# GpSimd's order of work in the prologue: w2 table before beta, diagonals last

## The diff under test

GpSimd's instructions after `centred4` are put in another order. The eight copies into `w2_wide` come before the wait for the taps instead of after `scale4`. `beta` and `scale4` follow, then the last two instructions for `bias4`, and the four diagonals come last. No instruction is added or taken away, and no other engine's program changes.

```diff
             then(nc.gpsimd.tensor_tensor(centred4, par[:, O_B:O_B + KC], par[:, O_M4:O_M4 + KC], ALU.subtract), 2)
 
+            for n, (e, k) in enumerate((e, k) for e in range(2) for k in range(KC)):
+                half = slice(e * CIN, (e + 1) * CIN)
+                at = 2 * (2 * k + e)
+                dst = w2_wide[half, k * P:(k + 1) * P].rearrange("p (g j) -> p g j", g=GROUPS)
+                nc.gpsimd.tensor_copy(dst[:, :, at:at + 2], w2_dense[half, k]).then_inc(tables, 1)
+                pool.wait_ge(tables, 4 + n)
+
             pool.wait_ge(taps_ready, 1)
             then(nc.gpsimd.tensor_tensor(after_bn2, dw_centred, scale2, ALU.mult))
...
             then(nc.gpsimd.tensor_tensor(scale4, par[:, O_G4:O_G4 + KC], inv4, ALU.mult))
-            for n, (e, k) in enumerate((e, k) for e in range(2) for k in range(KC)):
-                half = slice(e * CIN, (e + 1) * CIN)
-                at = 2 * (2 * k + e)
-                dst = w2_wide[half, k * P:(k + 1) * P].rearrange("p (g j) -> p g j", g=GROUPS)
-                nc.gpsimd.tensor_copy(dst[:, :, at:at + 2], w2_dense[half, k]).then_inc(tables, 1)
-                pool.wait_ge(tables, 4 + n)
+            then(nc.gpsimd.tensor_tensor(centred4, centred4, scale4, ALU.mult))
+            nc.gpsimd.tensor_tensor(bias4, centred4, par[:, O_B4:O_B4 + KC], ALU.add).then_inc(bias4_ready, 1)
             for k in range(KC):
                 nc.gpsimd.tensor_scalar(diagonal[:, k], ident, scale4[:, k:k + 1], None, ALU.mult)\
                     .then_inc(diagonal_ready, 1)
-            then(nc.gpsimd.tensor_tensor(centred4, centred4, scale4, ALU.mult))
-            nc.gpsimd.tensor_tensor(bias4, centred4, par[:, O_B4:O_B4 + KC], ALU.add).then_inc(bias4_ready, 1)
```

## What the kernel has to compute

```python
def bn(x, gamma, beta, mean, var):
    return gamma * (x - mean) * jax.lax.rsqrt(var + 1e-3) + beta

h = group_conv1x1(x, w1, b1)                     # 8 groups, 512 -> 128 channels
h = jax.nn.relu(bn(h, bn1_g, bn1_b, bn1_m, bn1_v))
h = channel_shuffle(h, 8)
h = bn(depthwise3x3(h, dw_w, dw_b), bn2_g, bn2_b, bn2_m, bn2_v)
h = bn(h, bn3_g, bn3_b, bn3_m, bn3_v)
h = bn(group_conv1x1(h, w2, b2), bn4_g, bn4_b, bn4_m, bn4_v)   # 128 -> 512
return jax.nn.relu(x + h)
```

## Baseline

| what | value |
|---|---|
| measured time, median | 158.17 us |
| the profiled execution's own time | 158.4 us |
| its span on the slowest core | 156.6 us |
| spans of the 8 cores | 153.8 to 156.6 us |
| VectorE busy | 132.4 us (85%) |
| TensorE busy | 132.2 us (84%) |
| ScalarE busy | 127.0 us (81%) |
| GpSimd busy | 10.4 us (7%) |
| transfers | 51.61 MB, 329 GB/s |

### Profiler output for the unedited kernel

One profiled execution on the slowest core, in us unless ns is written; L12 is line 12 of the kernel. 1 busy time (PEld: TensorE's weight loads), 2 busy tenths in 40 slices (PEclk: granted clock), 3 DMA queues, 4 the chain that ended last, 5 costly groups with the idle time before them and its releaser, 6 DMA issues.

```text
span 156.6 us, 1731 instructions; the slowest of 8 cores (153.8 to 156.6 us)
## 1 busy us (share of the span) xinstructions
PE 132.2 (84%) x528; PEld 54.9 (35%) x528; DVE 132.4 (85%) x172; ACT 127.0 (81%) x172; POOL 10.4 (7%) x30
## 2 busy tenths in 40 slices
PE   6252929989999999999999999999999695999950
PEld 2000312333343444343443443434434252554310
DVE  0067939599999999999999999999999999999150
ACT  3023073799999999999999999999999997799920
POOL 4028920000000000000000000000000000000000
PEclk9999995799999999999999999999999998799999
DMA  4999999999999999999999999999999988789995
GB/s 90 256 312 330 301 304 336 349 352 317 352 332 317 356 340 352 337 340 327 343 368 412 352 338 352 349 351 343 350 346 340 342 319 337 288 359 343 358 373 216
DMA packets 7353, 51.61 MB, mean 329 GB/s; under 512 B 816, under 2 KB 944, under 8 KB 5552
## 3 DMA queue, kind: packets, MB, share of 16 engines
q1 hardware_dynamic: 7200, 51.38, 95.2%
q10 hardware_dynamic: 144, 0.12, 0.3%
HBM read 25.81 MB, written 25.69 MB: 329 GB/s over the span
## 4 chain that ended last, share of the span: by engine, by line
DVE 38%; PE 19%; issue 15%; ACT 14%; POOL 5%; DMA 4%; POOLq 0%; DVEq 0%; ACTq 0%
DVE s_sb L420 33%; PE ps L490 16%; ACT ps L344 7%; DMA const_sb<-consts 4%; PE ps L477 4%; ACT x_sb L350 3%; POOL x_sb L297 2%; DVE s_sb L408 2%; POOL x_sb L300 2%; ACT r_sb L323 2%; ACT s_sb L334 1%; ACT w_sb L314 0%; DVE x_sb L456 0%; DVE newton L390 0%; DVE newton L389 0%
## 5 line engine op out<-in xcount | busy, mean ns | idle before, releaser
L420 DVE SCALAR_TENSOR_TENSOR s_sb<-r_sb,const_sb,s_sb 128x770 f32<-128x770 f32 (+7 forms) x144 | 123.7, 922 | 5.5 <-ACT r_sb L323 2.6
L490 PE MATMUL ps<-s_sb,w_sb 128*128 128x392 f32 x256 | 99.9, 526 | 9.4 <-DVE s_sb L420 3.2
L344 ACT ACTIVATE ps<-x_sb,work_sb 128x784 f32<-128x784 f32 (+1 forms) x72 | 69.1, 961 | 6.2 <-POOL work_sb L303 6.2
L490 PEld LDWEIGHTS ps<-s_sb,w_sb 128*128 128x128 f32 x256 | 45.6, 195 | 63.9 <-ACT ps L344 23.9
L350 ACT ACTIVATE x_sb<-ps 128x784 f32<-128x784 f32 (+1 forms) x68 | 57.0, 882 | 3.7 <-PE ps L490 3.6
L477 PE MATMUL ps<-x_sb,const_sb 128*32 128x392 f32 x256 | 28.8, 567 | 8.0 <-DMA x_sb<-x 5.2
L323 ACT ACTIVATE r_sb<-ps,work_sb 128x784 f32<-128x784 f32 (+1 forms) x18 | 18.6, 1031 | 6.2 <-PE ps L477 3.7
L477 PEld LDWEIGHTS ps<-x_sb,const_sb 128*32 128x32 f32 x256 | 6.9, 117 | 27.1 <-issue 15.5
L334 ACT ACTIVATE s_sb<-r_sb,work_sb,const_sb 128x784 f32<-128x784 f32 (+1 forms) x11 | 11.9, 1082 | 0.1
L380 DVE TENSOR_SCALAR sq_in<-const_sb 128x7 f32<-128x7 f32 x1 | 0.2, 172 | 7.7 <-DMA const_sb<-consts 7.7
L408 DVE TENSOR_SCALAR s_sb<-r_sb,const_sb,work_sb 128x784 f32<-128x784 f32 (+1 forms) x7 | 4.4, 625 | 1.5 <-POOL work_sb L289 1.5
(11 more groups left out here) (29 smaller groups left out, 6.5 us busy)
## 6 DMA issues: line engine op xcount, KB each, us to landing
out<-x_sb SPq DMA_DIRECT2D x32, 784.0 KB, 9.0
x_sb<-x SPq DMA_DIRECT2D x14, 1568.0 KB, 41.4
x_sb<-x SPq DMA_DIRECT2D x4, 784.0 KB, 29.4
const_sb<-consts ACTq DMA_DIRECT2D x1, 117.5 KB, 6.9
```

The costliest lines, as they stand in the source:

```text
L344: nc.scalar.activation(pair(t), by_bank(on_chip(c, k, k + 1)), ACT.Identity, bias=bias4[:, k:k + 1]).then_inc(seeded, 1)
L420: nc.vector.scalar_tensor_tensor(dst, rows(r_rows(lo + dr, hi + dr), dc), tap_column(dr, dc), dst, ALU.mult, ALU.add).then_inc(done, 1)
L490: last = nc.tensor.matmul(bank(t, h), w2_sb[:, k * P:(k + 1) * P], s_rows(top, top + HALF_ROWS), start=False, stop=True, skip_group_check= ...
```

## Timing with the edit

Run time stayed within half a per cent, down by 0.24%.

The changed kernel took 157.78 us (median of 18 runs, 157.27 to 158.44) beside 158.18 us (157.62 to 158.77) for the kernel before in the same comparison: a ratio of 0.9976, 95% interval 0.9964 to 0.9987, or 0.4 us faster. The profiled execution of the changed kernel took 157.62 us, with spans of 153.9 to 155.9 us.

What follows compares the result with a forecast made beforehand. ScalarE and VectorE, nearly full from 20 to 150 us, were taken as the bound. VectorE's 1.98 us plus about 0.4, less beta's delay, made 1.7: 158.17 - 1.7 = 156.5 us, range 155.6 to 157.8.

Steps and rivals of the forecast that it cites:

- the transfers have room for an earlier finish: Near the end: the queue of stores still waits 9.0 us for ScalarE, so an earlier computation can shorten the time.
- The gain of the computation: VectorE's net gain at the start, paid at the end: 1.1 to 2.2 us, entered in the sum as 1.7.
- the wait of 1.98 us: VectorE idles 1.98 us for the third chunk's relu before its next tap; the change was to save it.
- some 0.4 of the next one: About 0.4 us of VectorE's wait for the following centre, counted as a further gain.
- nearly full from 20 us on: ScalarE and VectorE are both nearly full from 20 to 150 us, so waits at the start are paid at the end.
- w2 and conv2 move up: Diagonals done by about 18 us, in time for TensorE, so scaled w2 and first conv2 come earlier; no size given.
- the lower clock: Strongest way to the other side: beta 2.5 us late and an idler TensorE at its lower clock longer, ending at 158.8 us.
- The price of beta: At the start: GpSimd's early copies end near 11.1 us and make beta 0.1 to 0.7 us late, lessening VectorE's gain.
- The one copy of 0.20 us: One GpSimd copy, taken as beside an idle VectorE, against some 0.5 us for the others; about 0.35 each expected after.
- the seed: ScalarE's first seed, which idles 6.24 us for bias4; with bias4 at 13 to 14 us it goes ahead of 18.86.
- the third relu: ScalarE's relu of the third chunk, behind the seed: starts at about 18.9 us instead of 21.05, 2.1 earlier.

## Afterwards

### Why the prediction was right in its direction and wrong in its size

- **The main cause: the computation did end earlier, but the kernel's end is set by the transfers.** The last VectorE instruction came 4.2 us earlier (151.0 to 146.8 us, average of the cores), the time only 0.4 us (158.18 to 157.78). With 5.6 MB of the 51.4 MB of a core's traffic left out of both orders, the new one was 3.7 us faster than the old one (157.86 to 154.14). With all bytes and the computation delayed again by 2.0 us, the time rose by some 0.4 us (0 to 0.8, judged by the ratios of two comparisons).
- **The step that failed** was that the queue of stores waited 9.0 us for ScalarE near the end, "so the transfers have room for an earlier finish". Idle time of a queue was read as spare bandwidth. The transfers make a pause good: behind the pause that each core has near 128 us, core 0's stores ran at 372 to 397 GB/s, with 342 to 354 in its steady stretches near the end. Over 126 to 154 us the transfer engines were busy 0.87 of the time before the change and 0.93 after, averaged over the cores, but moved 333 and 339 GB/s, 2% more. Over 126 to 138 us core 0 of the changed kernel moved 343 GB/s with a pause in it, and 346 without the pause when the narrow store windows were taken out, which made the kernel slower still (1.003 of the kernel before instead of 0.9976). The room has to be reckoned in bytes: 51.61 MB at the mean of 344 GB/s that both kernels held from 10 to 126 us is 150 us, an estimate that leaves some 6 us of a 156 us span for the start, the pauses and the landing of the last store together. The Trainium skill's page "HBM Reference", section "Specifications (TRN2)", says that the two cores of a memory domain share about 716 GB/s, about 358 each when both stream, and that one alone gets about 425. The 342 to 354 of the steady stretches fit the full share. From 80 to 100 us, however, all eight cores moved 366 to 372 GB/s with their transfer engines busy 1.01 to 1.02, and in the 4 us behind the pause six of the eight had 390 to 409 at about the same time, each counted from its own start. There the traces do not agree with the page, and the measurement decides; why a core can exceed its share is not shown.
- **The gain of the computation was mis-sized**: 1.7 us forecast (the wait of 1.98 us and some 0.4 of the next one, less a delay of beta), 4.2 measured. The prediction took VectorE as nearly full from 20 us on; before the change it was busy 7.1 of the 10 us from 20 to 30, and after it 9.7. With bias4 moved ahead of the diagonals and the copies left late, the computation ended 1.8 us earlier (151.0 to 149.2). The other 2.4 come with the early copies, a split that rests on one profiled execution each. The traces show the way by w2: its product is done sooner, TensorE idles 1.5 instead of 3.1 us, the conv1 of the fourth chunk starts 2.5 us sooner and takes 1.52 instead of 2.84 us, and its relu starts at 24.34 instead of 28.14 (core 0 after, core 2 before). On that core 2 the granted clock was 0.66 over 20 to 30 us before, and it was 1.00 on all cores after; but two cores had the 2.84 us before at a granted clock of 1.00 too, so the clock is not shown as the whole reason. The prediction said that w2 and conv2 move up, but gave that no term, and it named the lower clock only as a danger of the change, and slow matmuls not as a cost already paid in the kernel before.
- **The price of beta was too high a guess**: 0.1 to 0.7 us late was forecast, none was seen. Eight copies took 0.205 us each beside VectorE's tiny instructions, not 0.35, and were done 0.75 us before the scaled taps that GpSimd waits for. In the kernel before they had taken 0.46 on average beside the taps of the first chunk. The one copy of 0.20 us there, which the prediction put beside an idle VectorE, began at 12.99 us, 0.01 after a tap. The Trainium skill's page "SBUF — State Buffer", section "SBUF: two separate sides", says that a GpSimd instruction that reads SBUF and a VectorE instruction with two SBUF inputs exclude each other for a whole instruction. By that rule the copies waited for taps of about 0.6 us before, and after had beside them instructions of at most 0.23 us; the traces agree.
- **Right**: bias4 came at 13.4 us, the seed went ahead, the third relu started on the end of its conv1, and the kernel got faster. The range of 155.6 to 157.8 us held the 157.78 at its very edge, and by luck: by the prediction's own sum that edge is a computation that gains 0.4 us, and it gained 4.2.

### What to carry to other kernels

When the transfers of a kernel are busy over 95% of the span, divide its bytes by the rate of a long stretch in which all cores transfer, before giving a gain of the computation any value at the end: what is left over is all that it can bring. A wait of the store queue for an engine is spare room only if the rate behind the pause is no higher than elsewhere. Where a gain in the computation vanishes, look how early it was made and how far it was carried: here it was whole at 34 us and still whole at the last tap, so the loss lay behind it. And where a blocked engine makes TensorE idle, look at the length of the next matmuls: their slower pace can be worth as much as the wait.

### What the runs showed of the hardware

- The same kernel before took 158.15 to 158.18 us in two comparisons and 159.47 us (158.88 to 160.59, 19 runs) on the chip of the runs with fewer bytes, with the delay and without the narrow windows. That chip's transfers are slower: from 10 to 126 us they were busy 1.00 of the time in every profile with all bytes, but moved 344 GB/s in the four profiles from elsewhere and 340.5 in the two from that chip. Over 116 us that 1% is 1.2 us of the 1.3, an estimate.
- Holding back stores (4, 3, then 2 out instead of 6) made the kernel faster than letting six out throughout: with six it took 159.99 us, and with the windows, on the same chip and even with its computation 2 us later, 159.36. With six, the transfer engines were busy only 0.45 of a core's last 4 us of transfers; with the windows 0.80 to 0.83.
- The 64x16 copy of GpSimd took 0.205 us on average beside VectorE's tiny instructions and 0.46 beside its taps.
- Sixteen f32 matmuls of conv1 (128x32 weights, 392 columns) took 2.2 to 2.84 us where TensorE had stood idle for 2.8 to 3.1 us just before the first conv2, and 1.52 where it had stood idle for 0.7 to 1.6. On two cores the 2.84 stood beside a granted clock of 1.00.
